# Query-key products in fp32 on two row groups, and value products two key tiles at a time, in the last attention of a four-layer network

**Trace summary.** How to read it: one execution, slowest core, us unless ns; L and a number is a source line. 1 busy time by engine, 2 the same in 40 slices (tenths; PEclk the granted TensorE clock), 3 DMA queues, 4 the chain that set the end, 5 groups by cost and what they waited for, 6 DMA issues and landing times. The chain is left out here.

```text
span 10199.2 us, 162234 instructions
## 1 busy us (share of the span) xinstructions
PE 7912.8 (78%) x43764; PEld 3748.0 (37%) x43764; DVE 6999.5 (69%) x15202; ACT 4769.8 (47%) x10416; POOL 1693.5 (17%) x1484
## 2 busy tenths in 40 slices
PE   4856777768655999999999999734854999999994
PEld 2423333325331333333333333312443444444442
DVE  4869999983434888888888888476422656656552
ACT  0273333333225888888888888210274222222220
POOL 0006777762210000000000000031342000000000
PEclk9969999999865999999999999866855999999996
DMA  4147666661532001111110010222524334343425
GB/s 156 57 172 202 195 192 196 193 186 63 228 103 64 24 20 28 28 28 29 29 28 19 24 28 16 119 96 112 200 53 95 67 73 89 68 91 70 81 49 171
DMA packets 436731, 953.54 MB, mean 93 GB/s; under 512 B 141949, under 2 KB 270389, under 8 KB 408824
## 3 DMA queue, kind: packets, MB, share of 16 engines
q1 hardware_dynamic: 431000, 939.87, 32.2%
q10 hardware_dynamic: 5184, 7.08, 0.2%
HBM read 694.01 MB, written 252.72 MB: 93 GB/s over the span
## 5 line engine op out<-in xcount | busy, mean ns | idle before, releaser
L2350 DVE TENSOR_REDUCE at_nmax<-at_ps 128x384 f32 (+1 forms) x2592 | 1438.8, 555 | 494.5 <-PE at_ps L2180 479.1
L2281 ACT ACTIVATE at_junk<-at_ps,at_nmax 128x384 bf16<-128x384 f32 x2592 | 1508.2, 582 | 500.6 <-DVE at_nmax L2350 468.4
L2326 DVE SCALAR_TENSOR_TENSOR at_w<-at_ps,at_e 128x384 f32<-128x384 f32 x2592 | 1419.2, 548 | 35.4 <-PE at_ps L2180 29.2
L2278 ACT ACTIVATE at_e<-at_ps 128x384 f32<-128x384 f32 x2592 | 1253.0, 484 | 129.4 <-PE at_ps L2180 126.2
L2696 ACT ACTIVATE at_w<-at_ps 128x768 f32<-128x768 f32 x648 | 524.9, 810 | 1604.6 <-PE at_ps L2633 1604.6
L2733 DVE TENSOR_REDUCE at_nmax<-at_ps 128x1 f32<-128x384 f32 x1296 | 683.7, 554 | 583.7 <-PE at_ps L2611 526.0
L2180 PE MATMUL at_ps<-at_ka,at_qa 96*128 96x384 bf16 x2592 | 889.2, 343 | 232.8 <-ACT at_junk L2281 146.1
L799 POOL TENSOR_TENSOR ss_read<-ss_state,ss_cb 128x768 f32<-128x768 f32 x576 | 1042.1, 1809 | 146.5 <-DVE ss_state L926 109.9
L871 ACT ACTIVATE ss_ps<-ss_dt,ss_a_rate 128x768 f32<-128x768 f32 x576 | 521.3, 905 | 917.6 <-DVE ss_state L926 911.9
L2180 PE MATMUL at_ps<-at_qa,at_ka 99*128 99x384 bf16 x2592 | 863.7, 333 | 83.0 <-ACT at_e L2278 58.3
L2180 PE MATMUL at_ps<-at_kb,at_qb 96*128 96x384 bf16 x2592 | 881.3, 340 | 0.0
(11 more groups left out here) (218 smaller groups left out, 13238.9 us busy)
## 6 DMA issues: line engine op xcount, KB each, us to landing
ss_cb<-c_rows SPq DMA_DIRECT2D x1152, 192.0 KB, 3.5
split<-ps_p SPq DMA_DIRECT2D x72, 576.0 KB, 6.1
gn_x<-x SPq DMA_DIRECT2D x12, 2304.0 KB, 19.1
plain<-ps_y SPq DMA_DIRECT2D x24, 1152.0 KB, 4.2
at_rel<-rel_h SPq DMA_DIRECT2D x108, 216.0 KB
xn<-gn_x SPq DMA_DIRECT2D x9, 2304.0 KB, 9.6
at_xs<-split SPq DMA_DIRECT2D x36, 576.0 KB
at_xs<-split SPq DMA_DIRECT2D x36, 432.0 KB
```

Source lines behind the costliest of these rows:

```text
L2278: act.activation(e[:, (NC * k + c) % EB, :], bank(SCORE_B, c), ACT.Exp).then_inc(s_keys_exped, 1)
L2281: act.activation(junk[:, c % NA, :], bank(SCORE_A, c), ACT.Exp, bias=nmax[:, ta + k, c:c + 1], accum_out=zsum[:, ta + k, c:c + 1]).then_in ...
L2326: dve.scalar_tensor_tensor(w[:, k, c * SW:(c + 1) * SW], bank(GATE, c), 1.0, e[:, (NC * k + c) % EB, :], ALU.mult, ALU.mult, accum_out=dpa ...
L2350: dve.tensor_reduce(nmax[:, ta + k, c:c + 1], bank(SCORE_A, c), AX.X, ALU.max, negate=True).then_inc(s_max_taken, 1)
```

**Timings so far.**

- time, median of 3 runs: 10197.33 us (10193.87 to 10199.09)
- profiled execution, time: 10201.11 us
- profiled execution, span: 10199.2 us
- TensorE busy: 7912.8 us, 78%
- VectorE busy: 6999.5 us, 69%
- ScalarE busy: 4769.8 us, 47%
- stretch from 7900 to 9900 us (in the relative attention), of each 200 us: TensorE 186 to 188 busy, VectorE 118 to 123, ScalarE 51 to 53
- granted TensorE clock there: 1.00

**Reference program.**

```python
NH, HD = (6, 64)
SCALE = HD ** (-0.5)
b, h, w, c = x.shape                       # 2, 48, 48, 384
hw = h * w                                 # 2304
qkv = x.reshape(b, hw, c) @ qkv_w + qkv_b
...
attn = jnp.einsum('bqd,bkd->bqk', q * SCALE, k)
rel_h = jnp.einsum('bhwc,hkc->bhwk', r_q, Rh)
rel_w = jnp.einsum('bhwc,wkc->bhwk', r_q, Rw)
attn = attn.reshape(b * NH, h, w, h, w) + rel_h[:, :, :, :, None] + rel_w[:, :, :, None, :]
attn = jax.nn.softmax(attn.reshape(b * NH, hw, hw), axis=-1)
out = jnp.einsum('bqk,bkd->bqd', attn, v)
```

**Modification.** The logits' query-key products no longer use three bf16 matmuls on stacked parts, but one fp32 matmul with the 64 channels of `plain_q` and `plain_k`: of a step's two products (the two halves of 384 queries) one lies in partitions 0 to 63, the other in 64 to 127. The matmul with the relative bias now comes first in the accumulation and is issued between the second and the third scoring chunk. The value products are issued for two key tiles in every second step, and `w` has four buffers. The bf16 tiles `ka`, `kb`, `kc`, `qa`, `qb` and their loads are gone, `k32` and `q32` with theirs are new.

```diff
                 steps(dve, pair, sums=sums, logs=logs, flush=flush)
 
 
-def relative_attention(nc, nhb, dh, q, k, rel_w, rel_h, v_dram, att_out, sum_out, bias_dram, ind, ind_a, identb):
+def relative_attention(nc, nhb, dh, q, k, plain_q, plain_k, rel_w, rel_h, v_dram, att_out, sum_out, bias_dram, ind, ind_a, identb):
 
     SW = 384
     QC = 768
...
     NU = nhb * NQ
     CHUNKS = TQ * NKC
     PER = 3
+    WB = 4
     TURN, SUMS = 13, 14
     G = 128 // dh
     GZ = 4
...
         ys = ph.sb("ys", [NY, 2, NBX, QC], BF16)
         kx = ph.sb("kx", [128, 2, L], BF16)
         ky = ph.sb("ky", [NY, 2, L], BF16)
-        ka, kb, kc = (ph.sb(n, [128, 2, L], BF16) for n in ("ka", "kb", "kc"))
-        qa, qb = (ph.sb(n, [128, 2, QC], BF16) for n in ("qa", "qb"))
+        k32 = ph.sb("k32", [128, 2, L])
+        q32 = ph.sb("q32", [128, 2, SW])
         rel = ph.sb("rel", [REL + 3, 2, VAR, QC], BF16)
         indt = ph.sb("ind", [REL + 3, L], BF16)
         v = ph.sb("v", [128, 2, QT, dh])
         idb = ph.sb("idb", [128, 128], BF16)
-        w = ph.sb("w", [128, 3, QC])
+        w = ph.sb("w", [128, WB, QC])
         acc = ph.sb("acc", [128, 2, QC])
         ones = ph.sb("ones", [128, 32])
         nmax = ph.sb("nmax", [128, TQ, NKC])
...
              "const zero scored maxed link bparts turn turned biasout keys exp acc outprod osb sumprod zsb").split())
         s_a, s_b, s_k, s_bias_row, s_stored, s_zstored = (
             [ph.sem(f"{n}{r}") for r in range(2)] for n in ("a", "b", "k", "brow", "stored", "zstored"))
-        A_LOADS, B_LOADS, K_LOADS = 9, 9, 12
+        A_LOADS, B_LOADS, K_LOADS = 9, 7, 8
 
         def bank(n):
             return ps[:, n, 0:SW]
...
 
                 def load_keys(h):
                     r = h % 2
-                    k0, k1, k2 = (of_head(k[p], h) for p in range(3))
+                    k0, k1 = (of_head(k[p], h) for p in range(2))
                     for dst, src in ((kx[XQ:XQ + dh, r, :], k0), (kx[XR:128, r, :], k0[0:NR]), (ky[YR:YR + dh - NR, r, :], k0[NR:dh]),
-                                     (ky[YQ:YQ + dh, r, :], k1), (ka[0:dh, r, :], k0), (ka[dh:128, r, :], k0),
-                                     (kb[0:dh, r, :], k1), (kb[dh:128, r, :], k1), (kc[0:dh, r, :], k0),
-                                     (kc[dh:128, r, :], k2)):
+                                     (ky[YQ:YQ + dh, r, :], k1), (k32[0:dh, r, :], of_head(plain_k, h)),
+                                     (k32[dh:128, r, :], of_head(plain_k, h))):
                         sp.dma_start(dst, src).then_inc(s_k[r], 16)
                     for i in range(2):
                         sp.dma_start(v[:, r, i * QT // 2:(i + 1) * QT // 2, :],
...
 
                     h, c = units[u]
                     r, part = u % 2, slice(c * QC, (c + 1) * QC)
-                    q0, q1, q2 = (of_head(q[p], h)[:, part] for p in range(3))
-                    for dst, src in ((qa[0:dh, r, :], q0), (qa[dh:128, r, :], q1), (qb[0:dh, r, :], q2),
-                                     (qb[dh:128, r, :], q0)):
-                        sp.dma_start(dst, src).then_inc(s_b[r], 16)
+                    for sub in range(NSUB):
+                        at = c * QC + sub * SW
+                        sp.dma_start(q32[sub * dh:(sub + 1) * dh, r, :], of_head(plain_q, h)[:, at:at + SW])\
+                          .then_inc(s_b[r], 16)
                     for half in range(2):
                         sp.dma_start(rel[0:REL_W, r, half:VAR:2, :], rel_w[h, :, :, part].rearrange("b y n -> y b n"))\
                           .then_inc(s_b[r], 16)
...
                                          skip_group_check=True)
                     last.then_inc(s_scored, 1)
 
-                def keys(u, m):
+                def key_bias(u, m):
 
                     h, c = units[u]
-                    r, rk, b = u % 2, h % 2, QT * u + m
+                    r, b = u % 2, QT * u + m
                     if m == 0:
                         pe.wait_ge(s_b[r], 16 * B_LOADS * (u // 2 + 1))
                         pe.wait_ge(s_bias_row[r], 16 * VAR * (u // 2 + 1))
-                        pe.wait_ge(s_k[rk], 16 * K_LOADS * (h // 2 + 1))
                     if b >= 2:
 
                         pe.wait_ge(s_exped, b - 1)
                     for sub in range(NSUB):
-                        out = bank(B_BANK + NSUB * (b % 2) + sub)
-                        part = slice(sub * SW, (sub + 1) * SW)
-                        for n, (kk, qq) in enumerate(((ka, qa), (kb, qa), (kc, qb))):
-                            pe.matmul(out, tile(kk[:, rk, :], m), qq[:, r, part], start=n == 0, stop=False,
-                                      skip_group_check=True)
-                        last = pe.matmul(out, tile(indt[:, :], m), rel[:, r, 2 * (m % NBX) + m // NBX // HALF, part],
-                                         start=False, stop=True, skip_group_check=True)
+                        pe.matmul(bank(B_BANK + NSUB * (b % 2) + sub), tile(indt[:, :], m),
+                                  rel[:, r, 2 * (m % NBX) + m // NBX // HALF, sub * SW:(sub + 1) * SW],
+                                  start=True, stop=False, skip_group_check=True)
+
+                def keys(u, m):
+
+                    h, c = units[u]
+                    r, rk, b = u % 2, h % 2, QT * u + m
+                    for sub in range(NSUB):
+                        rows = slice(sub * dh, (sub + 1) * dh)
+                        last = pe.matmul(bank(B_BANK + NSUB * (b % 2) + sub), tile(k32[rows, rk, :], m),
+                                         q32[rows, r, :], start=False, stop=True, skip_group_check=True)
                     last.then_inc(s_keys_scored, 1)
 
                 def values(u, m):
...
                     pe.wait_ge(s_exped, b + 1)
                     for g in range(G):
                         last = pe.matmul(ps[g * dh:(g + 1) * dh, O_BANK + u % 2, 0:SW], v[:, h % 2, m, :],
-                                         w[:, b % 3, g * SW:(g + 1) * SW], start=m == 0, stop=m == QT - 1,
+                                         w[:, b % WB, g * SW:(g + 1) * SW], start=m == 0, stop=m == QT - 1,
                                          skip_group_check=True)
                     last.then_inc(s_output, 1)
 
...
 
                 for u in range(-1, NU):
                     for m in range(QT):
+                        before, after = steps(m)[:2], steps(m)[2:]
                         if u + 1 < NU:
-                            for a in steps(m):
+                            for a in before:
+                                score(u + 1, a)
+                        if u >= 0:
+                            key_bias(u, m)
+                        if u + 1 < NU:
+                            for a in after:
                                 score(u + 1, a)
                         if u >= 0:
                             keys(u, m)
-                            if m:
-                                values(u, m - 1)
+                        if u >= 0 and m and m % 2 == 0:
+                            for n in (m - 2, m - 1):
+                                values(u, n)
                         if m == TURN and u + 1 < NU:
                             turn(u + 1)
                         if m == SUMS and u >= 1:
                             sums(u - 1, u + 1)
                     if u >= 0:
-                        values(u, QT - 1)
+                        for n in (QT - 2, QT - 1):
+                            values(u, n)
                 sums(NU - 1, NU)
 
             @block.scalar
...
                 def expo(u, m):
                     b = QT * u + m
                     act.wait_ge(s_keys_scored, b + 1)
-                    if b >= 3:
-                        up, mp = (b - 3) // QT, (b - 3) % QT
-
-                        act.wait_ge(s_output, b - 2)
+                    if b >= WB:
+                        up, mp = (b - WB) // QT, (b - WB) % QT
+
+                        act.wait_ge(s_output, b - WB + 1)
                         act.wait_ge(s_acc, (QT - 1) * up + max(mp, 1))
                     st = ps[:, B_BANK + NSUB * (b % 2):B_BANK + NSUB * (b % 2) + NSUB, 0:SW]
-                    act.activation(w[:, b % 3, :].rearrange("p (a b) -> p a b", b=SW), st, ACT.Exp).then_inc(s_exped, 1)
+                    act.activation(w[:, b % WB, :].rearrange("p (a b) -> p a b", b=SW), st, ACT.Exp).then_inc(s_exped, 1)
 
                 def take(u):
                     act.wait_ge(s_output, QT * (u + 1))
...
                     if m == 1:
                         if u >= 2:
                             dve.wait_ge(s_zprod, u - 1)
-                        dve.tensor_tensor(acc[:, u % 2, :], w[:, (b - 1) % 3, :], w[:, b % 3, :], ALU.add).then_inc(s_acc, 1)
+                        dve.tensor_tensor(acc[:, u % 2, :], w[:, (b - 1) % WB, :], w[:, b % WB, :], ALU.add).then_inc(s_acc, 1)
                     else:
                         dve.wait_ge(s_acc, (QT - 1) * u + m - 1)
```

(34 more changed lines are left out.)

**Forecast.** TensorE was taken to lead the relative attention: 12 x 0.50 + 6 x 0.32 = 7.9 us a unit, 285 us for 36, less up to 65 us, 260 likeliest. Predicted 9,935 us, between 9,860 and 10,050.

**Effect.** The edit saved 2.5% of the run time.

The kernel after takes 9940.69 us (median of 4 runs, 9939.7 to 9942.48), the kernel before 10195.6 us beside it (4 runs, 10190.96 to 10199.09): the ratio is 0.9749, interval 0.9735 to 0.9763, 255 us less. The spans of the two profiled executions, 10199.2 and 9940.6 us, differ by 258.6 us.

The account below looks back on a forecast made before the run.

Parts of the forecast that it names:

- The bias products move ahead of the third chunk and fill its 0.32 us wait: Scoring step: two bias products fill TensorE's 0.32 us wait for VectorE, so TensorE could come to about 3.0 us.
- Two fp32 products on two row groups overlap as the value products do: Key products: two fp32 products, 384 columns and 64 contraction rows each, overlap and take 0.80 us; no row priced them.
- this way of ending at about 10,450 us: Row groups don't run at the same time: keys cost 1.60 us, not 0.80, 518 us more; slower overall had 0.10.
- Values in pairs pass the second one 0.15 us cheaper, 0.07 a step: Value products issued for two key tiles together: the second pair costs 0.15 us less, 0.07 us a step.
- The step without scores: Six of a unit's 18 steps: 2.21 - 1.05 + 0.80 - 0.07 = 1.89 us, still set by TensorE.
- I take off a little for fp32 products that change from row to column groups: Change of groups without overlap on TensorE: some 0.2 us in every second step, 65 us less gain.
- VectorE has 2.67 us, and its order leaves a wait of some 0.4 us in the light step, 0.2 on average: Scoring steps: VectorE adds before the next first chunk, so uneven TensorE steps leave 0.4 us waiting in the light one.
- I estimate 3.20 us: Step with scores: 3.20 us after the change against 3.70 before, 0.50 us less in twelve steps a unit.
- Loads change little and are hidden: Loads of the relative attention: little change, hidden, no time counted for them.

**Why the prediction was right, and where its terms were off.**

The main cause: TensorE sets the relative attention's pace, and the change shortens its step in three places: 0.33 us of bias products move into a wait of 0.48 us, the keys become cheaper by 0.14 us, and the value products by 0.08 us. Two were measured alone in the kernel before, the third by taking it out of the final kernel:

| what | ratio to the time before | us |
|---|---|---|
| bias products moved into TensorE's wait for VectorE's first maximum, alone | 0.9863 | -136 |
| six bf16 key products replaced by two fp32 ones on two row groups, alone | 0.9919 | -81 |
| value products for two key tiles at a time: 0.9749 with it, 0.9784 without | -0.0035 | -36 |
| sum: 0.0137 + 0.0081 + 0.0035 = 0.0253 | 0.9747 | -253 |
| the whole change | 0.9749 | -255 |

The three add up within the intervals (each ratio is known to about 0.0015 to 0.002). The kernel after without the pairs keeps the fourth buffer of `w` and has 0.9784, where the first two rows alone make 0.9782, so no gain of that buffer by itself is seen; it wasn't timed alone. The larger half of the gain comes from an order of issue, not from the cheaper product. In the final kernel the place of the bias is worth about as much: with the bias products put back behind the third chunk it takes 129 us more.

In what follows, a step runs from one pair of key products to the next. A scoring step has three chunks of the next unit's scores, of which the third waits for VectorE's maximum of the first. With value products issued in pairs, a light step has none and a heavy step those of two key tiles.

Where it shows in the trace: of the 36 units, 35 score the next one while they attend. A full unit went from 58.24 us (exponentials at 8993.39 and 9051.63 in the kernel before) to 51.00 us (8998.27 to 9049.27 after), 7.24 us; times 35 this is 253 us, and the last unit's 18 steps save 0.21 us each, 4 us: 257 of the 258.6 us between the two spans.

- "The bias products move ahead of the third chunk and fill its 0.32 us wait": right in the mechanism, not in the size, since by the starts the wait was 0.48 us and 0.15 us of it are left. In the kernel before, the third scoring chunk started 1.16 us after the first, because it waits for the maximum of the first; with bf16 keys and the bias moved, it still started 1.16 us after, and the step fell from 3.70 to 3.38 us. Alone this made the kernel 136 us faster.
- "Two fp32 products on two row groups overlap as the value products do": right, and all hangs on it. The two take 0.85 us; with both on the same 64 rows they take 1.48 us, and the kernel takes 10352.86 us, 162 us more than the kernel before. The prediction had put this way of ending at about 10,450 us; it was oversized, since it added a full 0.80 us for the second product, where the second costs 0.63 us. By these figures some 0.2 us (0.85 - 0.63) are paid once for a run of such products and not for each; whether at its start or its end isn't shown. The Trainium skill, TensorE: Matmul & The Clock Gate, Part 3, says that small matmuls whose tiles lie in different row groups run at the same time; the 0.85 and 1.48 us agree for fp32 with 64 rows.
- "Values in pairs pass the second one 0.15 us cheaper, 0.07 a step": right. Two pairs of value products take 1.44 us instead of 2 x 0.80, 0.08 us a step, and with the value products put back into every step the kernel took 9974.48 us, 34 to 39 us more (directly, or each against the kernel before beside it).
- The step without scores was forecast at 1.89 us and takes 2.00: the price of the keys was mis-sized. Six bf16 products were taken as 1.05 us (1.40 / 8 x 6); they start 0.165 us apart, 0.99 us, and the rest of the 1.40 us is the pause between bf16 and fp32, which didn't go but now stands ahead of the keys (0.44 us from the chunk to the keys, 0.34 before). The two fp32 products were taken as 0.80 us, from the value products and not from a row of their own, and take 0.85. Hence 2.21 - 0.99 + 0.85 - 0.08 = 1.99 us. The 0.11 us too little in six steps of 36 units are 24 us.
- "I take off a little for fp32 products that change from row to column groups": wrong in its reason. The prediction's sum was 285 us, it set up to 65 us against it for that change and took 25 off for its likeliest value of 260. No 0.2 us of that kind are seen: the keys' 0.85 us are the same whether value products on column groups or scores follow. What brings 285 down to the measured 255 is the 24 us of the step without scores and a few us more, such as those of the last unit, which scores none and so gains less. That the likeliest value, 9,935 us, came so near 9940.69 is in part luck.
- "VectorE has 2.67 us, and its order leaves a wait of some 0.4 us in the light step, 0.2 on average": the failed step. There the third chunk starts 1.21 us after the first instead of 1.16, a delay of 0.05 us. The 2.67 us are the sum of two shown durations, 1.72 us for three maxima and 0.95 for the addition; the 0.4 us fit their distance from TensorE's 3.0 us less some 0.7 us of value products. By the starts the maxima take 0.47 us each and the addition 0.87, 2.28 us in all; the rest of the 1.72 is overlap and VectorE's own waiting for the third chunk. TensorE's light step without the delay takes 1.16 + 0.44 + 0.85 = 2.45 us, so VectorE has less to do in it than TensorE and not more. The 0.05 us left come from the addition, which starts behind the third maximum and is still running when the next first chunk ends.
- "I estimate 3.20 us" for the step with scores, where 3.19 was measured: the sum of 3.0 for TensorE and 0.2 for waiting holds, but its parts don't stand where they were put. TensorE's own part is 0.68 (two chunks) + 0.33 (bias) + 0.44 + 0.85 + 1.44 / 2 = 3.02 us. The forecast came near it since it had the gain of the keys 0.11 us too large and the wait that the bias fills 0.16 us too small. The waiting is 0.15 us in every scoring step, ahead of the third chunk, and 0.05 us more in every second one, 0.18 on average. The prediction had nothing left of the first and 0.2 for the second. Two pairs of errors cancel, which is luck.
- "Loads change little and are hidden": right. ScalarE's wait from its table load at the stage's start to its first exponential is 76.9 us before and 72.6 after. The kernel before with only the bias products moved, which has the old loads, has 76.8 us, and the four other variants, with the new ones, 71.0 to 74.0. So the smaller loads are worth some 4 us there; they show nowhere else.

**What to carry to other kernels.**

A wait in the engine that sets the pace can take in ready work of the same engine up to its own length: here 0.33 us of bias products went into 0.48 us, and the distance from the first scoring chunk to the third stayed at 1.16 us. Before looking for a cheaper operation, look for one behind the wait that doesn't depend on what is waited for. Three bf16 products against one fp32 product with 64 rows paid here only because two of the fp32 ones share the array: measure the pair together and on one row group, and price a second pair by what it adds (0.64 us), not by the distance that the first one alone takes (0.80 us). Count the pause at a change from bf16 to fp32 once per run of fp32 products, and group them.

Don't add up shown durations to get an engine's work. VectorE's 1.72 + 0.95 = 2.67 us are 2.28 us by the starts, and the forecast wait of 0.4 us is about as large as that difference.

**What the runs showed of the hardware.**

- Two overlapped fp32 products of 384 columns take 0.85 us on two row groups and 0.80 us on two column groups; each further pair on the column groups adds 0.64 us (1.44 us for two pairs), four times the 0.165 us between bf16 products of the same size. Two 64-row products on the same row group take 1.48 us, 0.63 us more than on two.
- A change from a bf16 product of full height to fp32 products on part of the array costs about 0.1 us: 0.44 instead of 0.34 us behind a scoring chunk, 0.42 instead of 0.33 us behind the two bias products. The Trainium skill, TensorEngine Tiling, Key Properties, says that a change of tiling mode drains TensorE; the 0.1 us don't speak against that. Whether they belong to the tiling mode or to the type, no run here tells. The keys' 0.85 us are the same ahead of fp32 value products on column groups as ahead of the next step's bf16 scores, so the one change costs no more than the other; what either costs isn't shown.
- The idle time that the profile gives ahead of a matmul understates a wait. In the kernel before, the timeline of all engines has for the third chunk:

```profile
9005.44 0.10 PEld L2608 LDWEIGHTS at_ps<-at_kx,at_xs 128*128 128x128 bf16 x1 [0.49 <-DVE at_nmax L2733]
9005.44 0.34 PE L2608 MATMUL at_ps<-at_kx,at_xs 128*128 128x384 bf16 x1 [0.32 <-DVE at_nmax L2733]
```

  By the starts the wait was 1.16 - 2 x 0.34 = 0.48 us, as the weight load's row says and not the matmul's. 0.33 us of bias products went in, and 0.15 us were left over (9026.61 - 9026.13 - 0.33 in the kernel after).
- VectorE's rows overlap too: the addition is shown as 0.95 us, and the maximum behind it starts 0.87 us after it (9021.25 and 9022.12 in the kernel after); a maximum is shown as 0.55 us, and the next starts 0.47 us after it. A row of several instructions can hold a wait: three maxima are shown as 1.71 us, with the third 0.68 us behind the second.
